# Half of the query and key projections of seven head pairs made during the scan, kept in DRAM and loaded back, and the next pair's work put in other slots

**Trace summary.** One profiled execution on the slowest core, in us unless ns is written; L12 is line 12 of the kernel. 1 busy time (PEld: TensorE's weight loads), 2 busy tenths in 40 slices (PEclk: granted clock), 3 DMA queues, 4 the chain that ended last, 5 costly groups with the idle time before them and its releaser, 6 DMA issues.

```text
span 694.8 us, 18119 instructions; the slowest of 8 cores (691.9 to 694.8 us)
## 1 busy us (share of the span) xinstructions
PE 582.7 (84%) x3849; PEld 463.8 (67%) x3849; DVE 639.5 (92%) x5433; ACT 531.8 (77%) x2260; POOL 326.5 (47%) x646
## 2 busy tenths in 40 slices
PE   4466666899996689999668999888999999999996
PEld 2344434666664467666446676677899999999886
DVE  2799999999999999999999999978799899999876
ACT  2788888788887788888778888845777887887852
POOL 1444454777754367675536777407134224225001
PEclk9999999999999999999999999999999999999999
DMA  4122212000000000000000000050435545354410
GB/s 111 33 77 69 70 24 71 2 1 2 2 1 3 1 2 2 2 3 2 1 2 2 3 0 2 2 103 9 117 77 118 112 104 125 77 128 101 95 29 17
DMA packets 18061, 29.58 MB, mean 43 GB/s; under 512 B 1824, under 2 KB 5792, under 8 KB 17952
## 3 DMA queue, kind: packets, MB, share of 16 engines
q1 hardware_dynamic: 17952, 28.41, 17.9%
HBM read 27.88 MB, written 0.52 MB: 41 GB/s over the span
## 4 chain that ended last, share of the span: by engine, by line
DVE 50%; PE 35%; POOL 7%; issue 4%; ACT 3%; DMA 1%; DVEq 0%; POOLq 0%; ACTq 0%
DVE terms L1077 9%; DVE terms L1044 8%; PE bank L1705 7%; DVE bank L1054 7%; PE bank L1736 7%; DVE k_scores L1069 6%; PE bank L1368 5%; DVE terms L1057 5%; DVE terms L1064 5%; DVE coeffs L1082 4%; PE bank L1481 2%; PE bank L1749 2%; PE bank L1750 2%; POOL ln_tmp L502 2%; PE bank L1532 2%
## 5 line engine op out<-in xcount | busy, mean ns | idle before, releaser
L1461 PE MATMUL bank<-base_scores,raw 32*32 32x31 f32 (+15 forms) x896 | 131.0, 230 | 80.8 <-DVE raw L1064 66.3
L1461 PEld LDWEIGHTS bank<-base_scores,raw 32*32 32x32 f32 x896 | 79.2, 135 | 152.6 <-DVE raw L1064 132.1
L762 ACT ACTIVATE bank<-k_scores,shift 32x32 f32<-32x32 f32 x448 | 140.1, 313 | 47.7 <-DVE k_scores L1069 33.0
L771 ACT ACTIVATE k_scores<-bank,coeffs 32x31 f32<-32x31 f32 (+1 forms) x448 | 121.8, 272 | 20.1 <-PE bank L1461 10.0
L1077 DVE CUSTOM_DVE_ANT_0 terms<-k_scores,bank 32x32 f32<-32x32 f32 x446 | 113.6, 255 | 3.4 <-ACT k_scores L771 1.5
L1069 DVE SCALAR_TENSOR_TENSOR k_scores<-bank,score,shift 32x1 f32<-32x1 f32 x447 | 91.0, 204 | 0.0
L1044 DVE CUSTOM_DVE_ANT_0 terms<-k_scores,bank 32x32 f32<-32x32 f32 x447 | 88.8, 199 | 0.1
L1057 DVE CUSTOM_DVE_ANT_0 terms<-k_scores,bank 32x32 f32<-32x32 f32 x447 | 80.2, 179 | 0.0
L1064 DVE CUSTOM_DVE_ANT_0 terms<-coeffs,bank 32x32 f32<-32x32 f32 x448 | 76.3, 170 | 0.0
L1054 DVE RECIPROCAL bank<-bank 32x1 f32<-32x1 f32 x448 | 73.1, 163 | 1.2 <-ACT bank L762 0.7
L502 POOL TENSOR_TENSOR vm<-vm 128x256 f32<-128x256 f32 (+1 forms) x32 | 19.0, 594 | 115.6 <-DVE vm L1181 114.3
(11 more groups left out here) (267 smaller groups left out, 1728.6 us busy)
## 6 DMA issues: line engine op xcount, KB each, us to landing
gate_ring<-gates_dram SPq DMA_DIRECT2D x28, 512.0 KB, 6.9
wraw<-in_wsplit SPq DMA_DIRECT2D x21, 256.0 KB, 2.8
wo<-in_wo SPq DMA_DIRECT2D x16, 256.0 KB, 7.2
gate_ring<-gates_dram SPq DMA_DIRECT2D x4, 384.0 KB, 8.4
gate_ring<-gates_dram SPq DMA_DIRECT2D x4, 128.0 KB, 8.0
rows<-in_rows SPq DMA_DIRECT2D x1, 320.0 KB, 5.2
xs<-in_x SPq DMA_DIRECT2D x1, 256.0 KB, 3.2
w<-in_w SPq DMA_DIRECT2D x1, 256.0 KB, 5.9
```

What stands on the lines that cost most here:

```text
L762: nc.scalar.activation(by_slot(e_row[n % 2]), row(m, u), ACT.Exp, bias=shift[:, n % 2:n % 2 + 1], scale=-1.0, accum_out=z_row[n % 2]).then ...
L771: nc.scalar.activation(key_block(m)[:, u, after(u):], column_bank[:, 0:ROWS - after(u)], ACT.Identity, scale=coeffs[:, m % 2, 1, c:c + 1]) ...
L1461: nc.tensor.matmul(column_bank[:, 0:ROWS - after(u)], raw[:, n % 4, 0:1].to_broadcast([KEYS, KEYS]), base_scores[:, m % 2, after(u):ROWS], ...
```

**Starting point.**

| | before |
|---|---|
| time, median of 3 | 696.38 us (696.31 to 712.84) |
| profiled execution | 696.63 us; span of its slowest core 694.8 us, of the others 691.9 to 692.7 us |
| busy, share of the span | DVE 92%, PE 84%, ACT 77%, POOL 47% |
| chain that ended last | DVE 50%, PE 35%, POOL 7%, issue 4%, ACT 3% |

**Reference program.**

```python
# part 1: a scan over 448 tokens, each step needs the result of the one before
def step(buf, q_i):                      # buf: the last 64 values
    ki = concatenate([buf, zeros])
    alpha = softmax(einsum('bwd,d->bw', q_i[:, None, :] * ki, w2_w) + w2_b)
    v_i = einsum('bwd,bw->bd', ki, alpha)
    return concatenate([buf[:, 1:], v_i]), v_i
y = tanh(v_local) * feature + feature    # then a layer norm, added to x
# part 2: attention of 16 heads of 64, values and outputs by gated experts (2 of 8)
q = _rope(einsum('bsd,hdp->bhsp', x, Wq))     # the first 32 of 64 numbers are rotated
k = _rope(einsum('bsd,hdp->bhsp', x, Wk))
v = einsum('bsd,bhse,hedp->bhsp', x, gate_v, Wv)
o = softmax(q @ k^T / 8) @ v
src2 = einsum('bhsp,bhse,hepd->bsd', o, gate_o, Wo)
# part 3: layer norm, feed-forward of 512, layer norm
```

**Modification.** For head pairs 1 to 7 the queries and keys of token tiles 0 and 1 are projected during the scan, in blocks j = 0 and 1 after the next token tile has been finished (14 projections of 3 matmuls in four blocks of the scan), copied out of PSUM by ACT, rotated by POOL in eight groups, and stored in a DRAM tensor by two DMAs. One DMA for each pair (256 KB) loads them back into `qk_sb` during the attention. There the slot of a projection remains once per pair (token tiles 2 and 3). The work for the next pair has new slots: values in 1 and 4, projection in 2, head 0 in 5. The rotation of VectorE is done once per pair, its first three operations with slot 2 and the addition with slot 3. Both heads are transposed into the bank of the projections. One step of the scan's own list moves (V_LOG, from step 7 to 6). The keys' second copy (`keys_again`) is not changed and stays on ACT.

```diff
@@ -47,8 +47,8 @@
-T_HEAD1, T_QK, T_HEAD0 = 0, (2, 4), 6
-T_VALUES = (1, 3)
+T_HEAD1, T_QK, T_HEAD0 = 0, 2, 5
+T_VALUES = (1, 4)
 VALUES_BANK, QK_BANK, TURNED_BANK = 4, 6, 3
@@ -84,7 +84,7 @@
-V_TRANSPOSE, V_EXP, V_LOG, V_SIGMOID, X1_STATS, X1_MOMENTS = (0, 2), (0, 5), (0, 7), (0, 9), (0, 12), (0, 13)
+V_TRANSPOSE, V_EXP, V_LOG, V_SIGMOID, X1_STATS, X1_MOMENTS = (0, 2), (0, 5), (0, 6), (0, 9), (0, 12), (0, 13)
 X2_STATS, X2_MOMENTS, X2_TRANSPOSE, XT_COPY = (1, 4), (1, 5), (1, 11), (1, 13)
@@ -92,6 +92,11 @@
+PAIRS_AHEAD = (((5, 6, 7), (11, 2, 13), (13, 3, 15)), ((2, 6, 5), (5, 5, 7), (7, 3, 9), (13, 2, 15)))
+KNOWN_AHEAD, LATER_PAIRS = 2, PAIRS - 1
+AHEAD_FROM = (0, len(PAIRS_AHEAD[0]))
+
@@ -113,7 +118,7 @@
-def build(nc, ins, out, gates_dram):
+def build(nc, ins, out, gates_dram, qk_dram):
     with ExitStack() as ctx:
@@ -186,6 +191,8 @@
         wraw = early("wraw", [P, 2, 512])
+        qk_ahead = early("qk_ahead", [P, LATER_PAIRS, 4, PD])
+        ahead_turned = early("ahead_turned", [P, 2 * 4, NROT])
         v_units = early("v_units", [P, 2 * PAIR_SLOTS, E * PD])
@@ -270,7 +277,7 @@
             x2_ready x2_transposed xtn_ready logits e_gate e_held xhi_ready xlo_ready
-            v_mm qk_mm vm_ready v_ready qk_ready qk_transposed qk_high kh_cleared kh_ready qk_low
+            ahead_mm ahead_moved ahead_ready ahead_stored qk_loaded v_mm qk_mm vm_ready v_ready qk_ready qk_transposed qk_high kh_cleared kh_ready qk_low
             s_mm s_max s_exp p_transposed pT_ready o_mm o_ready o_turned u_ready uT_sb uT_low wo_split sum_inverted y_mm yT_ready z_transposed
@@ -306,7 +313,7 @@
-            return bank[TURNED_BANK if (n, head) == (0, 1) else QK_BANK if n == 0 or head else VALUES_BANK]
+            return bank[TURNED_BANK if (n, head) == (0, 1) else QK_BANK]
@@ -321,6 +328,13 @@
+
+        def pair_ahead(m, i):
+
+            t, j = known(m)
+            if not t or j >= len(PAIRS_AHEAD) or i >= len(PAIRS_AHEAD[j]):
+                return None
+            return (t - 1) * LATER_PAIRS + AHEAD_FROM[j] + i
@@ -364,6 +378,17 @@
                 load_output_weights(h)
+            for t in range(KNOWN_AHEAD):
+                sp.wait_ge(s["ahead_ready"], LATER_PAIRS * (t + 1))
+                sp.dma_start(qk_dram[t], qk_ahead[:].rearrange("p n a r -> p (n a r)")).then_inc(s["ahead_stored"], 16)
+            sp.wait_ge(s["ahead_stored"], 16 * KNOWN_AHEAD)
+
+            def load_queries_keys(hp):
+
+                sp.wait_ge(s["qk_transposed"], 2 * hp)
+                rows_ = qk_dram[:, :, (hp - 1) * 4 * PD:hp * 4 * PD].rearrange("t p r -> p t r")
+                sp.dma_start(qk_sb[:, 0:KNOWN_AHEAD, :, :].rearrange("p t a r -> p t (a r)"), rows_).then_inc(s["qk_loaded"], 16)
+
@@ -371,12 +396,16 @@
                     load_gates(h, columns, s[sem_])
+                if i == 0:
+                    load_queries_keys(1)
             for h in range(GATE_SLOTS, H):
...
                 load_gates(h, slice(0, S), gates_loaded(h))
+                if h % 2 == 0 and h // 2 + 1 < PAIRS:
+                    load_queries_keys(h // 2 + 1)
             for i, part in enumerate(TILE_HALVES):
@@ -589,6 +618,21 @@
+            def rotate_ahead(t, begin, end):
+
+                pool.wait_ge(s["ahead_moved"], t * LATER_PAIRS + end)
+                x = qk_ahead[:, begin:end, :, :].rearrange("p n a r -> p (n a) r")
+                n, hr = 4 * (end - begin), NROT // 2
+                turned = ahead_turned[:, 0:n, :]
+
+                def table(rows_, a, z):
+                    return rows_[:, t:t + 1, a:z].to_broadcast([P, n, z - a])
+
+                op(turned[:, :, 0:hr], x[:, :, hr:NROT], table(sin_t, 0, hr), ALU.mult)
+                op(turned[:, :, hr:NROT], x[:, :, 0:hr], table(sin_t, hr, NROT), ALU.mult)
+                op(x[:, :, 0:NROT], x[:, :, 0:NROT], table(cos_t, 0, NROT), ALU.mult)
+                nc.gpsimd.tensor_tensor(x[:, :, 0:NROT], x[:, :, 0:NROT], turned, ALU.add).then_inc(s["ahead_ready"], end - begin)
+
@@ -596,8 +640,12 @@
                         known_x2(t)
+                        if t:
+                            rotate_ahead(t - 1, 1, 3)
                     elif j == 2:
                         hold_gates(t)
+                        if t:
+                            rotate_ahead(t - 1, 5, 7)
                     elif j == 3:
@@ -617,8 +665,12 @@
                         known_x1(t)
+                        if t:
+                            rotate_ahead(t - 1, 0, 1)
                     elif j == 1:
                         known_xt_split(t)
+                        if t:
+                            rotate_ahead(t - 1, 3, 5)
                     elif j == 2:
@@ -813,6 +865,14 @@
                             take_half(t, n, bank[bank_])
+                for i, (_, bank_, taken) in enumerate(PAIRS_AHEAD[j] if j < len(PAIRS_AHEAD) else ()):
+                    n = pair_ahead(m, i)
+                    if u == taken and n is not None:
+                        if n >= LATER_PAIRS:
+                            act.wait_ge(s["ahead_stored"], 16)
+                        act.wait_ge(s["ahead_mm"], n + 1)
+                        to = qk_ahead[:, n % LATER_PAIRS, :, :].rearrange("p a r -> p (a r)")
+                        nc.scalar.copy(to, bank[bank_][:, 0:256]).then_inc(s["ahead_moved"], 1)
                 if (j, u) == V_EXP:
@@ -1128,26 +1188,36 @@
-            def rotate(b, hp, part):
-
-                dve.wait_ge(s["qk_mm"], b * (PAIRS * 2) + hp * 2 + part + 1)
-                x = bank[5 if (hp, part) == (0, 0) else QK_BANK][:].rearrange("p (t a r) -> p t a r", t=2, a=4)
-                o = qk_sb[:, 2 * part:2 * part + 2, :, :]
+            def projected(hp, part):
+                return bank[5 if (hp, part) == (0, 0) else QK_BANK][:].rearrange("p (t a r) -> p t a r", t=2, a=4)
+
+            def turn(hp, part):
+
+                dve.wait_ge(s["qk_mm"], hp + part + 1)
+                dve.wait_ge(s["qk_ready"], hp + part)
+                x = projected(hp, part)
                 hr = NROT // 2
-                if part == 0:
-                    dve.wait_ge(s["qk_transposed"], b * (2 * PAIRS) + hp * 2)
-
-                dve.wait_ge(s["qk_ready"], b * (PAIRS * 2) + hp * 2 + part)
...
                 done(nc.vector.tensor_tensor(turned_by[:, :, :, hr:NROT], x[:, :, :, 0:hr], table(sin_t, hr, NROT), ALU.mult))
-                done(nc.vector.tensor_tensor(x[:, :, :, 0:NROT], x[:, :, :, 0:NROT], table(cos_t, 0, NROT), ALU.mult))
-                nc.vector.tensor_tensor(o, x, turned_by[:], ALU.add).then_inc(s["qk_ready"], 1)
+                return own.count(nc.vector.tensor_tensor(x[:, :, :, 0:NROT], x[:, :, :, 0:NROT], table(cos_t, 0, NROT), ALU.mult))
+
+            def add_turned(hp, part, turned):
+
+                if hp:
+                    dve.wait_ge(s["qk_transposed"], hp * 2)
+                own.written(turned)
+                nc.vector.tensor_tensor(qk_sb[:, 2 * part:2 * part + 2, :, :], projected(hp, part), turned_by[:], ALU.add)\
+                    .then_inc(s["qk_ready"], 1)
+
+            def rotate(hp, part):
+                add_turned(hp, part, turn(hp, part))
             dve.wait_ge(s["loaded_late"], 16 * len(LATE))
+            dve.wait_ge(s["ahead_stored"], 16 * KNOWN_AHEAD)
             done(nc.vector.tensor_tensor(x1n[:, KNOWN, :], xs[:, KNOWN, :], attn_b, ALU.add))
@@ -1194,14 +1264,19 @@
+                turned_n = 0
+
...
+                    nonlocal turned_n
                     if t == T_HEAD1 and not first:
...
                         low_parts(b * PAIRS + hp + 1, 0)
-                    if t in T_QK and not ending:
-                        rotate(*following, T_QK.index(t))
+                    if t == T_QK and not ending:
+                        turned_n = turn(following[1], 1)
+                    if t == T_QK + 1 and not ending:
+                        add_turned(following[1], 1, turned_n)
                     if t in T_VALUES and not ending:
@@ -1335,12 +1410,12 @@
             done(nc.vector.memset(turned_by[:, :, :, NROT:], 0.0))
-            rotate(0, 0, 0)
+            rotate(0, 0)
             dve.wait_ge(s["xhi_ready"], 1)
...
             hold_gates()
-            rotate(0, 0, 1)
+            rotate(0, 1)
             first_choice()
@@ -1500,6 +1575,7 @@
                 if (j, u) == X2_TRANSPOSE:
+                    pairs_moved(m, 2)
                     pe.wait_ge(s["known_x2"], t + 1)
@@ -1525,6 +1601,32 @@
+
+            def pairs_moved(m, i):
+
+                n = pair_ahead(m, i)
+                if n is not None:
+                    pe.wait_ge(s["ahead_moved"], n + 1)
+
+            def project_ahead(m, u):
+
+                for i, (made, bank_, _) in enumerate(PAIRS_AHEAD[known(m)[1]] if known(m)[1] < len(PAIRS_AHEAD) else ()):
+                    n = pair_ahead(m, i)
+                    if u == made and n is not None:
+                        t, pair = divmod(n, LATER_PAIRS)
+                        if pair == 0:
```

(51 more changed lines are left out.)

**Forecast.** TensorE was taken to bound the attention and VectorE (DVE) the scan. The terms -5.0 (projections), -0.5 (pair 0) and +0.8 (scan) gave -4.7 us, with 0.3 given back for waits: 692.0 us, 689.3 to 695.3 for 8 in 10.

**Outcome.** New time over old: 1.0016, so close to no change.

| | before | changed |
|---|---|---|
| time, median of 22 | 695.83 us | 697.06 us |
| ratio of changed to before | | 1.0016, 95% interval 1.001 to 1.0021 |
| a pair in the steady attention | 25.08 us | 25.20 us |
| first maximum of pair 0 to head 1 of pair 1 | 21.05 us | 20.63 us |

The change made the kernel 0.16% slower. VectorE is DVE in the rows, ScalarE is ACT and GpSimd is POOL. First the cores: span and mean clock (0.675 and 0.677 come from the scan, where cores 5 and 7 show 0.50; in the attention they are at 1.00).

A forecast was written before the change was run, and what follows sets the result against it.

The forecast's parts named there:

- the waits of the new slots: Attention: the small waits of before stay rather than vanish; 0.3 us given back for waits in the new slots.
- TensorE sets the pace: Attention: TensorE is the bounding engine, busy 21.90 of 22.00 us, against VectorE 20.08 and ACT 16.86.
- the term of 0.71 us per pair: Attention: one projection of 0.71 us leaves the chain in each of seven pairs, 5.0 us; a pair then takes 24.4 us.
- VectorE's share would stay where it was: Attention: one rotation of 1.59 us less per pair keeps VectorE's share while TensorE gets shorter, so the gain is paid in full.
- Pair 0: Start of attention, waiting on VectorE more than on TensorE: may gain about 0.5 us more.
- The scan: Scan, bound by VectorE: blocks taking the moved projections run some 1% slower over about 60 us, costing 0.6 to 0.9 us.
- The loads: Attention: 256 KB per pair has four to five slots to arrive, DMA 0.43 busy, so not on the chain.
- The rival that the prediction named: Attention and scan: shorter slots expose softmax and splitting, 0.8 us per pair; with a scan wait, 698 us; no separate chance given.
- Its other half, 1.5 us in the scan: Scan: POOL's rotations delay the next block's means, a wait of 1.5 us; no separate chance given.

**Why the prediction of 692.0 us was wrong.**

The prediction said that the attention is bound by TensorE, that a projection of 0.71 us leaves each of seven pairs (-5.0 us), that pair 0 gains 0.5 us more, that the scan pays 0.8 us, and that the waits in the new slots stay as small as they were (0.3 us in all). The kernel went from 695.83 to 697.06 us. A pair of heads has eight slots; what is made in them for the next pair are its values, a projection, and the transposes of its heads on TensorE, each followed by VectorE's splitting of the head (two operations, `sq` and `sk`).

**The step that failed is the last: the waits of the new slots.** Each steady pair got 0.8 us of waits more, a little above what it had lost in work. The main cause is that VectorE's subtraction `uT_lo` (both inputs in SBUF) met a split of the output weights by POOL just ahead of head 0's splitting: with POOL's second split of each pair moved away and nothing else, a pair went from 25.20 to 24.34 us, 0.86 us less, and the kernel took 691.72 us. The rest is 0.36 us: with head 0 back in slot 6 and nothing else, which takes away both, a pair took 23.98 us and the kernel 690.61 us. There no second `uT_lo` is lengthened either, so the rest is put down to the slot of head 0 itself; no run has that slot alone. These are TensorE's waits in one pair of the changed kernel (core 5), then VectorE and POOL just ahead of them.

```profile
564.66 0.66 PE L1443 MATMUL bank<-ident,probs 128*128 128x128 f32 x4 [0.56 <-ACT probs L974]
...
565.64 1.08 PE L1807 MATMUL bank<-v_all,pT 128*128 128x64 f32 x8 [0.22 <-ACT o_sb L990]
```

```profile
560.14 1.51 DVE L1315 TENSOR_TENSOR uT_lo<-u_sb,uT_hi 128x512 fp32r<-128x512 f32 x1
561.68 0.68 DVE L1260 SCALAR_TENSOR_TENSOR sq<-bank,sq 64x512 fp32r<-64x512 f32 x1
562.38 0.69 DVE L1262 TENSOR_TENSOR sk<-bank,sk 64x512 fp32r<-64x512 f32 x1
563.10 0.69 DVE L1289 TENSOR_REDUCE smax<-bank 128x1 f32<-128x512 f32 x1
```

```profile
560.06 1.04 POOL L482 TENSOR_TENSOR whi<-wo,zeros 128x512 fp32r<-128x512 f32 x1
561.18 1.60 POOL L712 TENSOR_TENSOR wlo<-wo,whi 128x512 fp32r<-128x512 f32 x1
```

POOL's copy (`whi`) began 0.08 us ahead of `uT_lo` and ended at 561.10; `uT_lo` ended at 561.65 instead of about 560.8. Behind it stand the two operations that split head 0 (1.4 us), and only then the maximum on which the exponential, and so TensorE's transposes, wait. In the kernel before the second copy of POOL stood beside the rotation, which lengthened nothing (core 5, VectorE, then POOL):

```profile
584.23 0.28 DVE L1145 TENSOR_TENSOR turned_by<-bank,rope 128x128 f32<-128x128 f32 x1
584.43 0.28 DVE L1146 TENSOR_TENSOR turned_by<-bank,rope 128x128 f32<-128x128 f32 x1
584.74 0.43 DVE L1147 TENSOR_TENSOR bank<-bank,rope 128x256 f32<-128x256 f32 x1
```

```profile
584.45 1.04 POOL L453 TENSOR_TENSOR whi<-wo,zeros 128x512 fp32r<-128x512 f32 x1
```

POOL's first split of a pair lengthens one `uT_lo` to 1.33 us in every one of these kernels, before as after, far from head 0; it is the second that moved. What the first costs was not tried. By runs, with the length of a pair:

| kernel | pair, us | the `uT_lo` that POOL's second split meets |
|---|---|---|
| before | 25.08 | none lengthened |
| before, POOL's second split earlier | 25.65 | 1.30 us, between two rotations |
| changed | 25.20 | 1.51 us, head 0's splitting right behind |
| changed, POOL's second split earlier | 24.34 | none lengthened |
| changed, second value in slot 3 | 24.91 | 1.23 us, splitting right behind |
| changed, head 0 in slot 6 | 23.98 | none lengthened |
| changed, all slots as before | 23.98 | 1.68 us, a slot with room behind |

So the meeting costs its full length (0.55 us longer, 0.57 us per pair; 0.83 and 0.86) when the splitting follows, nearly its full length between two rotations (0.62 and 0.57), and nothing when a slot with room lies behind. The value's slot does not make it: back in slot 3 alone it left 24.91 us. With POOL's splits moved and nothing else the changed kernel took 691.72 us, with the old slots 690.35 us, against 695.5 to 696.0 us of the kernel before beside them. The new slots gave back what the moved projections saved.

**TensorE sets the pace, and the term of 0.71 us per pair: the pace right with the old slots, the term too small.** With the old slots a pair is 25.08 - 23.98 = 1.10 us shorter. The 0.39 us beyond the projection are waits of the kernel before that are gone: from 505 to 640 us of its core 5 TensorE's weight loads waited five times, up to 0.3 us, for the exponentials and five times, up to 0.3 us, for nothing that the profile shows, 3.2 us together; with the old slots it was once each, 0.7 us together (core 1). That VectorE has one rotation of 1.59 us less is the likely reason; no run isolated it. The prediction had kept these waits. It had also said that VectorE's share would stay where it was; it fell, from 20.08 to 19.25 of 22 us, and the new waits came all the same.

**Pair 0: right.** From VectorE's first maximum to TensorE's transposes of head 1 of pair 1 it took 20.63 us instead of 21.05 on undisturbed cores, 0.4 us less where 0.5 was forecast.

**The scan: mis-sized.** 0.8 us was expected, and the scan's column matmuls ran from 22.0 to 452.0 us where they had run from 22.0 to 452.1. The light blocks passed 352 instructions of VectorE in 30 us with the projections and without. TensorE busy for 24.78 instead of 19.62 us of 30 did not bring about the difference to the blocks with the experts' values (347 to 349), from which the 0.8 us were read. That reading was high for its own rows too: 3 of 352 instructions is 0.85% of some 60 us, 0.5 us.

**The loads: right.** A load of 256 KB landed in 7.6 us and nothing waited for it.

**The rival that the prediction named** (shorter slots leave softmax and splitting longer than TensorE's work, 0.8 us per pair) had the place, and the size of 0.8 us by luck: what it describes is at most the 0.36 us of head 0's slot, and the larger part, VectorE's meeting with POOL, is not in it. Its other half, 1.5 us in the scan, did not come. VectorE's share had been read as an average of the pair, while the question was what stands right ahead of and behind the splitting in a slot of 2.62 us, and which operation of POOL runs beside it.

**What is left open.** On an undisturbed core the parts give about +0.2 us: -0.4 in pair 0, 151.17 - 150.45 = +0.7 in the six steady pairs (medians of the undisturbed cores), 0 to -0.2 behind them. The median of the kernel rose by 1.2 us, and not in its slowest core alone: over the executions in the ratio the median span of all cores was 693.6 us, against 692.5 us in the kernel before, run beside the experiments, and the longest of eight 695.2 against 693.9 us. One source of longer cores shows in the profile: in some cores the granted clock drops in pair 0; here cores 6 and 7 of the changed kernel, the same 5 us:

```profile
475.00:480.00 5.00, 4.73 (x22) 4.16 (x23) 2.65 (x8) 2.06 (x6) 4.47 (x6) 0.66 0.00 0
```

```profile
475.00:480.00 5.00, 5.00 (x39) 4.33 (x37) 3.52 (x11) 3.23 (x9) 4.61 (x8) 1.00 0.03 10
```

Core 6, at 0.66 in the mean there, took 22.0 us for pair 0 where core 7 took 20.6. None of the eight cores in the profile of before had so long a pair 0 (21.0 to 21.3 us); one of four had it in the changed kernel, two of eight each in the runs with POOL's splits moved and with the second value in slot 3. The kernel before has a drop too, but later: its core 0 was at 0.76 over 490 to 495 us and took 151.9 us for the six steady pairs. Whether the change makes such drops more frequent or only moves them was not tried, and so about 1 us of the 1.2 stays unexplained. The drops also hide part of the gain of the old slots: an undisturbed core went from 692.2 to 684.9 us, 7.3 us less, and the kernel's time fell by 5.2 us.

**What to carry to other kernels.**

When an operation is put in another slot, what follows it on other engines moves too. Look at the helper engine's work that hangs on it, and at what it will stand beside; here the new slots brought POOL's split of the weights beside a VectorE subtraction with both inputs in SBUF. A lost microsecond costs nothing in a slot with room and its full length right ahead of work that feeds the bounding engine, so the room is to be read slot by slot and not from busy shares. Take such a change apart: the moved work with the old slots gained 0.8%, and with its new slots nothing was left.

**What the runs showed of the hardware.**

VectorE's `uT_lo` (two inputs in SBUF, 128x512) takes 0.68 us alone. Where a split of POOL had begun ahead of it and was still running, it ended 0.54 to 0.56 us after POOL did, in all of some 500 cases above 0.9 us between 500 and 655 us of these kernels (cores 4 to 7 of the changed one, all cores of the others): POOL until 561.10, `uT_lo` until 561.65; 560.46 and 561.02; 557.95 and 558.50; 558.18 and 558.73. That is what an operation looks like that does not run slower but waits for POOL's to end; the trace counts the wait as busy time and names no releaser. VectorE operations with one input in PSUM were not lengthened (0.68 us for the splitting of head 0 beside a POOL subtraction of 1.60 us). It goes both ways: with `uT_lo` begun first (556.55), POOL's addition of 64 columns (556.63) took 0.78 us instead of 0.32 (the changed kernel with head 0 in slot 6, core 1). The Trainium skill, "SBUF — State Buffer", section "Who interferes with whom", states that a VectorE instruction with two SBUF inputs contends with a GpSimd instruction that reads SBUF, since its second input comes through the port that the two share, and of that port pair: "it's an exclusive lock". The traces agree, with the numbers above.

During the scan some cores show a granted clock of 0.50, the level of 1.2 GHz (core 5 of the changed kernel), at which the column matmul took the same 230 ns in the median as in core 4 at 1.00; its span was no longer than the others' (692.0 us).
